# Router scores spread over the partitions by two small transfers instead of TensorE transposes, with fillers moved

**Profiler page.** One profiled execution on the slowest core, in us unless ns is written; L12 is line 12 of the kernel. 1 busy time (PEld: TensorE's weight loads), 2 busy tenths in 40 slices (PEclk: granted clock), 3 DMA queues, 4 the chain that ended last, 5 costly groups with the idle time before them and its releaser, 6 DMA issues.

```text
span 930.4 us, 23364 instructions
## 1 busy us (share of the span) xinstructions
PE 830.4 (89%) x8914; PEld 631.8 (68%) x8914; DVE 571.5 (61%) x1658; ACT 613.5 (66%) x1738; POOL 260.2 (28%) x324
## 2 busy tenths in 40 slices
PE   5779689999989999999989999899989999799785
PEld 2446456678766877678766877677767876677574
DVE  6656743785558646775658646784668645543634
ACT  1168465688568875787568866787668865688332
POOL 3420232221341133322342133323332043100533
PEclk9979789999999999999999999999999999999878
DMA  8220002200131003200131013200130012100100
GB/s 315 71 85 25 24 29 81 64 2 2 64 97 36 1 30 104 64 2 12 60 100 28 1 36 98 64 2 24 47 103 24 2 41 78 44 1 2 62 2 23
DMA packets 32477, 45.32 MB, mean 49 GB/s; under 512 B 3928, under 2 KB 26720, under 8 KB 32368
## 3 DMA queue, kind: packets, MB, share of 16 engines
q1 hardware_dynamic: 26944, 31.24, 10.4%
q0 software_dynamic: 4608, 12.59, 4.1%
q10 hardware_dynamic: 816, 0.00, 0.0%
HBM read 28.85 MB, written 14.97 MB: 47 GB/s over the span
## 4 chain that ended last, share of the span: by engine, by line
PE 67%; DVE 13%; ACT 8%; another core or an unknown queue 5%; issue 4%; DMA 1%; SPq 0%; POOL 0%; DVEq 0%; ACTq 0%; POOLq 0%
PE ps_unit L986 26%; PE ps_y L1099 8%; PE ps_unit L1036 6%; PE ps_turned L1150 6%; PE ps_scores L1124 4%; PE ps_turned L1170 4%; PE ps_unit L1041 3%; PE ps_turned L1185 3%; ACT probs L920 2%; PE ps_scores L1133 2%; DVE row_min L1413 1%; ACT probs L930 1%; DVE hn L1388 1%; DMA late<-in_L_wmod 1%
## 5 line engine op out<-in xcount | busy, mean ns | idle before, releaser
L920 ACT ACTIVATE probs<-ps_scores,row_min 128x192 f32<-128x192 f32 (+2 forms) x384 | 160.9, 424 | 109.0 <-DVE row_min L1413 62.8
L930 ACT ACTIVATE probs<-probs,row_inv 128x192 f32<-128x192 f32 (+2 forms) x384 | 155.4, 456 | 0.0
L1413 DVE TENSOR_REDUCE row_min<-ps_scores 128x2 f32<-128x512 f32 (+1 forms) x128 | 78.8, 616 | 109.1 <-remote 54.3
L1150 PEld LDWEIGHTS ps_turned<-ident,probs 64*128 64x128 f32 x1280 | 56.6, 140 | 96.8 <-issue 91.8
L986 PE MATMUL ps_unit<-xT,wqkv 128*128 128x512 f32 x384 | 112.6, 432 | 4.4 <-POOL xT L736 4.4
L1150 PE MATMUL ps_turned<-ident,probs 64*128 64x64 f32 x1280 | 81.8, 239 | 38.6 <-DVE loT L1430 28.5
L1099 PE MATMUL ps_y<-wprojT,hid_parts 128*128 128x256 f32 x768 | 106.0, 287 | 3.0 <-issue 2.8
L1099 PEld LDWEIGHTS ps_y<-wprojT,hid_parts 128*128 128x128 f32 x768 | 98.3, 192 | 12.4 <-issue 8.0
L986 PEld LDWEIGHTS ps_unit<-xT,wqkv 128*128 128x128 f32 x384 | 73.3, 199 | 26.1 <-issue 11.9
L986 PE MATMUL ps_unit<-h_parts,wfcT 128*128 128x512 f32 x336 | 90.2, 403 | 0.6 <-DVE h_parts L1349 0.6
L938 ACT ACTIVATE probsT<-ps_turned 128x384 f32<-128x384 f32 x128 | 61.8, 483 | 36.5 <-PE ps_turned L1175 24.5
(11 more groups left out here) (169 smaller groups left out, 1648.7 us busy)
## 6 DMA issues: line engine op xcount, KB each, us to landing
xa<-in_L_attn_x SPq DMA_DIRECT2D x8, 512.0 KB, 4.5
routed<-sorted_rows SPq DMA_DIRECT2D x16, 256.0 KB, 3.0
lx<-in_L_attn_x SPq DMA_DIRECT2D x8, 512.0 KB, 3.9
out_x<-spikes SPq DMA_DIRECT2D x16, 256.0 KB, 2.3
routed_out<-late SPq DMA_DIRECT2D x8, 256.0 KB, 2.1
full<-mod_rows SPq DMA_DIRECT2D x7, 256.0 KB, 4.3
sorted_rows<-hn,rank POOLq DMA_INDIRECT x64
gate_a<-mod_rows SPq DMA_DIRECT2D x8, 128.0 KB
```

The source lines that it names most:

```text
L920: ins = act.activation(probs[:, probs_buffer(n), probs_columns(s, part)], ps_scores[:, part, lo:hi], ACT.Exp, bias=row_min[:, n % 3, part: ...
L930: ins = act.activation(rows, rows, ACT.Identity, scale=row_inv[:, n % 3, part:part + 1])
L1150: ins = pe.transpose(ps_pT[:, c, i * W:(i + 1) * W], probs[rows, probs_buffer(n), run * P:(run + 1) * P], ident[rows, rows])
L1413: ins = dve.tensor_reduce(row_min[:, n % 3, :], ps_scores[:, :, lo:hi], AX.X, ALU.min)
```

**Timings so far.**

| | us |
|---|---|
| median of 3 runs | 933.65 (931.61 to 934.07) |
| the profiled execution: its own time / its span | 932.62 / 930.4 |
| TensorE (PE) busy | 830.4 (89%) |
| ScalarE (ACT) busy | 613.5 (66%) |
| VectorE (DVE) busy | 571.5 (61%) |
| GpSimd (POOL) busy | 260.2 (28%) |
| granted TensorE clock, mean | 0.962 |

**Task.**

```python
scores = einsum('bnd,d->bn', x, rt)        # one score per token, for rt_q and for rt_kv
idx    = argsort(scores)                   # the last 256 are routed
rq     = take_along_axis(x, iq[:, :, None], 1)
```

**Patch.** For all iterations but the setup, `SR` is gone from TensorE and ScalarE. The SyncE queue stores the score column to memory (512 elements of 4 bytes), waits, and loads it back as a row to all 128 partitions; VectorE's compare waits for that load. The filler tables of the first, the middle and the last iterations are also rewritten: the first gets tables of its own, and units change slots in the other two.

```diff
+            def spread_score(segment, b, r):
+                sp.wait_ge(score_ready, 2 * b + 3 + r)
+                sp.dma_start(score_rows[r].rearrange("(t p) -> p t", p=P), score[:, r, :],
+                             allow_slow_non_contiguous=True).then_inc(score_stored, 16)
+                sp.wait_ge(score_stored, 32 * b + 16 * r + 16)
+                sp.wait_ge(compared, 2 * b + 2 + r)
+                if segment != "first" and r == 0:
+                    seal_waits(sp)
+                    wait_drained(sp, segment, b, ("HO", 0), ("HO", 1))
+                seal_waits(sp)
+                sp.dma_start(score_row, score_rows[r].partition_broadcast(P)).then_inc(row_loaded, 16)
...
                 sp.dma_start(lx[:, :, :], batch(x, b)).then_inc(lx_loaded, 16)
+                if not first and not last:
+                    spread_score(segment, b, 0)
+                    spread_score(segment, b, 1)
...
                 if tiles.start == 0:
-                    wait_drained(dve, segment, n - 1, ("SR", r))
+                    if segment == "start":
+                        wait_drained(dve, segment, n - 1, ("SR", r))
+                    else:
+                        dve.wait_ge(row_loaded, 32 * (n - 1) + 16 * r + 16)
...
 SLOT_UNITS = {
...
-    1: [("HO", 0), ("HT", 0)],
+    1: [("HT", 0), ("HO", 0)],
...
-    12: [("FD", 1), ("SR", 0), ("FC", 2), ("YA", 0), ("YA", 1)],
+    12: [("FD", 1), ("FC", 2), ("YA", 0), ("YA", 1)],
...
-    14: [("SR", 1), ("FD", 3), ("FC", 4), ("YA", 2), ("YA", 3)],
-    15: [("FD", 4), ("HK", 1), ("FC", 5), ("ZT", 0)],
-    16: [("YA", 4), ("FD", 5), ("HQ", 1), ("FC", 6)],
-    17: [("FD", 6), ("YA", 5), ("ZT", 1), ("FC", 7)],
-    18: [("RK", 1), ("YA", 6), ("NK", 0), ("FD", 7)],
-    19: [("NV", 0), ("YA", 7)],
-    20: [("LO", 0), ("NV", 2)],
-    21: [("LO", 1), ("NQ", 0)],
-    22: [("NV", 1)],
-    23: [("LO", 2), ("NQ", 1)],
+    14: [("FD", 3), ("FC", 4), ("YA", 2), ("YA", 3)],
+    15: [("FD", 4), ("HQ", 1), ("FC", 5), ("ZT", 0)],
+    16: [("YA", 4), ("FD", 5), ("FC", 6), ("HK", 1)],
+    17: [("YA", 5), ("FD", 6), ("RK", 1), ("ZT", 1), ("FC", 7)],
+    18: [("YA", 6), ("FD", 7), ("NQ", 0), ("YA", 7)],
+    19: [("NV", 0), ("LO", 0)],
+    20: [("NK", 0)],
+    21: [("LO", 1)],
+    22: [("NV", 2)],
+    23: [("LO", 2), ("NV", 1), ("NQ", 1)],
...
-POOL_SLOTS = {"rstd1": 3, "gather": 3, "rstd3": 7, "rstd2": 11, "norm_rows": 13, "scatter0": 17, "scatter1": 18}
-LAST_POOL_SLOTS = {"gather": 1, "rstd3": 6, "tail_gather": 20}
+POOL_SLOTS = {"rstd1": 3, "gather": 3, "rstd3": 8, "rstd2": 11, "norm_rows": 11, "scatter0": 18, "scatter1": 19}
+LAST_POOL_SLOTS = {"gather": 0, "rstd3": 7, "tail_gather": 21}
+FIRST_UNITS = {
...
+    8: [("WF", 0), ("HV", 0)],
+    9: [("WF", 3), ("HQ", 0), ("HV", 1)],
+    10: [("HK", 0)],
+    11: [("WF", 1), ("WP", 0)],
+    12: [("WP", 1), ("WP", 2)],
+    13: [("RK", 0), ("WP", 3)],
...
+    15: [("ZT", 0), ("WF", 2)],
...
```

More of the change, by code:

```diff
@@ L87 @@
 LAST_UNITS = {
-    0: [("K", 1), ("HT", 0), ("HT", 1)],
-    1: [("V", 3), ("HO", 0), ("HO", 1), ("LO", 3)],
-    3: [("HK", 0)],
+    0: [("V", 3), ("HT", 0)],
+    1: [("HT", 1), ("LO", 3), ("K", 1), ("HO", 1), ("HO", 0)],
+    2: [("HK", 0)],
     4: [("HQ", 0), ("HV", 1)],
-    6: [("HQ", 1)],
-    7: [("HV", 0)],
+    6: [("HK", 1)],
+    7: [("HV", 0), ("HQ", 1)],
     8: [("Z3", 0), ("Z3", 1)],
-    9: [("HK", 1), ("FC", 0)],
-    10: [("FD", 0), ("FC", 1), ("Q", 2)],
+    9: [("FC", 0)],
+    10: [("K", 2), ("FD", 0), ("FC", 1)],
     11: [("YA", 0), ("FD", 1)],
-    12: [("FC", 2), ("K", 2), ("FD", 2), ("YA", 1), ("FC", 3), ("YA", 2)],
-    13: [("FD", 3), ("Q", 3), ("K", 3)],
+    12: [("FC", 2), ("YA", 1), ("FD", 2), ("FC", 3), ("YA", 2)],
+    13: [("FD", 3), ("Q", 3), ("K", 3), ("Q", 2)],
     14: [("FC", 4), ("FD", 4)],
     15: [("FC", 5), ("FD", 5), ("YA", 3)],
-    16: [("YA", 4), ("FC", 6), ("YA", 5)],
-    17: [("FD", 6), ("FC", 7)],
-    18: [("FD", 7), ("HX", 0), ("HX", 1)],
+    16: [("YA", 4), ("FC", 6)],
+    17: [("FD", 6), ("FC", 7), ("YA", 5), ("HX", 0)],
+    18: [("FD", 7), ("HX", 1)],
     19: [("YA", 6), ("YA", 7)],
@@ L111 @@
 ROW_STAGES = {
-    1: ["stats1a"],
-    2: ["stats1b"],
+    2: ["stats1a", "stats1b"],
     3: ["center_a"],
@@ L138 @@
 }
-POOL_SLOTS = {"rstd1": 3, "gather": 3, "rstd3": 7, "rstd2": 11, "norm_rows": 13, "scatter0": 17, "scatter1": 18}
-LAST_POOL_SLOTS = {"gather": 1, "rstd3": 6, "tail_gather": 20}
[L142 to L145, removed]
+POOL_SLOTS = {"rstd1": 3, "gather": 3, "rstd3": 8, "rstd2": 11, "norm_rows": 11, "scatter0": 18, "scatter1": 19}
+LAST_POOL_SLOTS = {"gather": 0, "rstd3": 7, "tail_gather": 21}
+FIRST_UNITS = {
+    1: [("K", 1), ("K", 2), ("HT", 0)],
+    2: [("V", 3), ("Q", 2)],
+    5: [("Q", 3)],
+    6: [("HT", 1), ("K", 3)],
+    8: [("WF", 0), ("HV", 0)],
[4 more added lines that the diff above has]
+    13: [("RK", 0), ("WP", 3)],
+    14: [("HK", 1)],
+    15: [("ZT", 0), ("WF", 2)],
+    16: [("HQ", 1)],
+    17: [("RK", 1), ("ZT", 1)],
+    18: [("LO", 0), ("NK", 0)],
+    19: [("NV", 2), ("NV", 0)],
+    20: [("NQ", 0)],
+    21: [("LO", 1), ("NQ", 1)],
+    22: [("NV", 1)],
+    23: [("LO", 2)],
+}
+FIRST_ROWS = {
+    1: ["stats1a", "low0"],
+    2: ["stats1b", "low1"],
+    3: ["center_a"],
+    4: ["center_b"],
+    5: ["modulate"],
+    9: ["stats2"],
+    10: ["router0"],
+    11: ["router1"],
+    12: ["compare0a", "compare0b"],
+    14: ["norm2", "compare1a"],
+    16: ["compare1b"],
+}
+FIRST_POOL_SLOTS = {"rstd1": 2, "gather": 3, "rstd2": 11, "norm_rows": 14, "scatter0": 16, "scatter1": 18}
+FIRST_WEIGHTS = [u for units in FIRST_UNITS.values() for u in units if u[0] in ("WF", "WP")]
 PROJECTED_AHEAD = [("NQ", 1), ("NV", 0), ("NV", 1), ("NV", 2)]
 def slot_units(slot, first, last):
[L153 to L156, removed]
+    return (FIRST_UNITS if first else LAST_UNITS if last else SLOT_UNITS).get(slot, [])
 def slot_at(position, last):
@@ L275, in adaln_block_kernel @@
         sorted_rows = [nc.dram_tensor(f"sorted_rows{r}", [N, D], F32, kind="Internal").ap() for r in range(2)]
+        score_rows = nc.dram_tensor("score_rows", [2, N], F32, kind="Internal").ap()
         routed_out = nc.dram_tensor("routed_out", [N, D], F32, kind="Internal").ap()
@@ L423, in adaln_block_kernel @@
         score_ready = sem("score_ready")
+        score_stored = sem("score_stored")
+        row_loaded = sem("row_loaded")
         z_ready = sem("z_ready")
@@ L761, in iteration @@
                         unit(segment, b, u)
-                    at = LAST_POOL_SLOTS if last else POOL_SLOTS
+                    at = FIRST_POOL_SLOTS if first else LAST_POOL_SLOTS if last else POOL_SLOTS
                     if not last and s == at["rstd1"]:
@@ L873, in unit @@
                     ps, free = drain(segment, b, u)
-                    if i == 1 or segment != "start":
-                        act.wait_ge(compared, 2 * b + 2 + i)
+                    if i == 1:
+                        act.wait_ge(compared, 1)
                     act.activation(score_row, ps[:, :], ACT.Copy).then_inc(free, 1)
@@ L995, in unit @@
                     return
-                if segment == "first" and u in (("HV", 0), ("HV", 1)):
+                if segment == "first" and kind in ("HQ", "HK", "HV"):
                     pe.wait_ge(low_made, LOW_PARTS)
@@ L1062, in unit @@
                 elif kind == "SR":
-                    pe.wait_ge(score_ready, 2 * b + 3 + i)
+                    pe.wait_ge(score_ready, 1 + i)
                     for t in range(T):
@@ L1489, in stages @@
             def stages(segment, b, s, first, last):
-                for name in (LAST_ROWS if last else ROW_STAGES).get(s, []):
-                    if name == "add" and not first:
+                for name in (FIRST_ROWS if first else LAST_ROWS if last else ROW_STAGES).get(s, []):
+                    if name in ("low0", "low1"):
+                        routed_weights(int(name[-1]))
+                    elif name == "add":
                         add_rows(b - 1)
-                    elif name in ("stats3a", "stats3b") and not first:
+                    elif name in ("stats3a", "stats3b"):
                         stats3(b - 1, tiles=TILE_HALVES[name[-1]])
-                    elif name == "norm3" and not first:
+                    elif name == "norm3":
                         third_norm(b - 1)
-                    elif name[0] == "y" and not first:
+                    elif name[0] == "y":
                         neuron(b, int(name[1]), int(name[2]))
@@ L1517, in iteration @@
                     n = SLOTS * b + s
-                    if first and s in (2, 3):
-                        routed_weights(s - 2)
                     if not (last and s + 1 >= SLOTS):
```

**Forecast.** The prediction took TensorE to bound the loop: 933.65 - 8.1 us of removed transposes gave about 925.5 us, with round-trip waits mostly hidden and 1 us gained from moved fillers. It predicted 925 us, range 915 to 937 us.

**Effect.** New time over old: 1.082, so slower.

The kernel with the change takes 1009.88 us (median of 8 runs, 1008.0 to 1012.64) against 933.74 us before (931.26 to 935.0): 1.082 times as long, 95% interval 1.0803 to 1.0838. The profiled execution took 1013.95 us, its span is 1011.9 us.

What follows compares the result with a forecast made beforehand.

Steps and rivals of the forecast that it cites:

- What bounds the loop, and where the transposes lie: Middle slots: TensorE bounds the loop; both groups of score transposes, 0.58 us each, lie in its chain of waits.
- The store's time: Store of 512 separate score elements, ahead of VectorE's compare: estimated at 2.1 to 3.0 us, like 256 KB transfers.
- The load's time: Load of the score row to 128 partitions: 256 KB, put at 2.1 to 3.0 us after issue.
- The room for the round trip: First router, last score to VectorE's first compare: about 5.5 us before the round trip delays VectorE.
- the prediction's sum: Store plus load ahead of the compare: 4.2 to 6.0 us, a wait up to half a microsecond per iteration.
- The strongest way to a slower time: Store 3 us later, VectorE stalled, TensorE starved in seven iterations: 21 us lost, about 946 us; slower by over 0.3%: 0.18.
- the second router more room: Second router's score round trip: said to have more room than the first router's; no size given.
- The moved fillers: Fillers beside the remaining VectorE and ScalarE waits: a small gain, 1 us over all iterations.
- The gain of 8.1 us: TensorE, middle slots: two transpose groups fewer in each of seven iterations, 14 x 0.58 = 8.1 us saved.

**Why the prediction was wrong.**

The main cause of the outcome is the store of the score column. It writes 512 elements of 4 bytes that are neighbours in memory. The load that waits for it was issued only 9.1 to 13.4 us after it, although in the iteration looked at the store's packets were on record within some 2 us. VectorE, which takes its comparison of the scores with the row of all scores in its order, then stood still for the row for 78.9 us in the whole execution, and TensorE behind it; the time rose by 76 us. With the transposes put back in place of the store and load, and the rest of the change kept, the kernel took 940.75 us (930.34 us before on that chip); with the store and load alone put into the kernel before, 991.38 us (934.35 us before).

- **What bounds the loop, and where the transposes lie.** The prediction said that TensorE bounds it and that the two groups of transposes, 0.58 us each, lie in the chain. The trace before shows that, and the transposes are gone after.
- **The store's time is the step that failed.** The prediction put it at 2.1 to 3.0 us, from the rows of stores and loads of 256 KB. Those move rows of 1 KB; this one moves single elements side by side. The queue waited 10.3 us for it on average. The same 512 elements, stored into a spare tensor 64 bytes apart or 512, landed in 2.7 and 2.4 us. When the column was first turned by one transpose, so that the store wrote 4 runs of 512 bytes, the next transfer was issued 1.3 to 1.7 us after it in the iteration looked at. So neither the number of packets nor the way through memory is slow, but neighbouring elements written one by one; that the spare tensor is not read is the one other difference. The Trainium skill, "DMA: Bandwidth & Descriptors", section "Specifications", says that below 512 bytes the DMA engines read, modify and write. That fits elements that share a piece of memory waiting for one another, a mechanism that no run here shows; taken as a price for every small write it would not agree with the 2.7 us of single elements 64 bytes apart, and the measurement decides.
- **The load's time was put too low as well.** The prediction gave it the same 2.1 to 3.0 us. It landed in 5.0 us (median) in the changed kernel, and in 3.1 to 3.2 us where the stores were of the other kinds; why the two differ stays open. The kernel before already had a load of this form, one row of 512 elements to all 128 partitions, issued behind a load of 512 KB. With its 4.3 us the sum would have been 6.4 to 7.3 us, more than the room of 5.5 us. From the page before (issue, engine, count, KB each, median us to landing):

```profile
full<-mod_rows SPq DMA_DIRECT2D x7, 256.0 KB, 4.3
```

- **The room for the round trip** was read rightly, about 5.5 us between the last score and the comparison. With the store of 4 runs, store and load together took 4.7 us, within the 4.2 to 6.0 us of the prediction's sum. With the store of neighbours and the load behind it, one round trip, among the longest, measured 12.31 + 3.58 = 15.9 us, and VectorE waited 10.33 us.
- **The strongest way to a slower time** in the prediction was a store 3 us later, VectorE standing still in its order and TensorE out of turned probabilities. VectorE did stand still, but the store was 7 to 8 us later, and TensorE stopped at the rank counting, which takes VectorE's comparisons. The prediction also gave the second router more room. The two stores follow one another in the queue, so the second comparison waited too, 2.69 us in the iteration looked at.
- **What the stall sets off was not in the sum.** In the iteration looked at TensorE stood still for 9 us, and from about 453 to 463 us, the second half of that stand and 6 us of work behind it, its granted clock was 0.50 (1.2 GHz). Six matmuls of the network's first layer took 2.86 us there, against 1.39 us at the higher level. TensorE was busy 5.60 us in that stretch, so about half of it, 2.8 us, is an estimate of what the clock added; each of the six loop iterations has such a stretch.
- **The moved fillers** were given a small gain of 1 us. With the new tables and the transposes put back, the kernel took 1.0121 of the time before: they cost about 10 us. Of the 11.8 us that a loop iteration got longer, 1.9 are theirs (105.4 against 103.5 us); the store and load alone, on the old tables, added 8.4 us (111.9 us); the remaining 1.5 us came only with both. The loss of the new tables lies mostly where the clock is low: four of the five loop iterations measured have 3.4 us at a granted clock of 0.50, and TensorE is busy 99.7 us in them against 98.0 us before; the other one, without that stretch, took 104.1 us. Ahead of the fall TensorE had stood 2.05 us for VectorE, where the kernel before stood 0.46 us; but the iteration without a fall has that stand too, so it alone does not explain the fall. Which of the moves brings it was not isolated.
- **The gain of 8.1 us never showed.** With the old tables, one transpose in place of four, the small copy and the store of 4 runs, the kernel took 1.0122 of before. VectorE still waited 2.53 us for the row in the iteration looked at and TensorE 1.1 us behind it, and there too the clock fell to 0.50 for 3.4 us in each loop iteration: TensorE was busy 99.4 us, against 98.0 us before. A kernel with no score transposes and no wait for the row was not run, so what the transposes alone are worth stays open.

**What to carry to other kernels.**

Price a store by how its elements lie in memory, not by its bytes or its packets alone: 2 KB as neighbouring single elements took about four times as long as the same elements spread out, and far longer than 4 runs of 512 bytes. Before a value is sent through memory to save a fraction of a microsecond on the busy engine, lay the whole round trip (store, its completion, load) beside the time between the value and its first use. An engine that takes its work in order can make the others wait behind it: here, from 450.4 us until the row arrived at 453.95 us, no engine worked. Look at the granted clock behind a stall as well, as TensorE paid for it again there. Try a change of the schedule and a change of the mechanism apart from each other: here both cost time, and the change as a whole does not show how much each did.

**What the runs showed of the hardware.**

A store can be over on the DMA engines long before it is done: the records showed its packets in some 2 us, no DMA activity from 440.0 to 450.3 us, and the completion only after that. Single elements of 4 bytes, 512 of them from 128 partitions, took 9.1 to 13.4 us to memory as neighbours (7.5 to 12.2 us with the old tables), 2.7 us 64 bytes apart and 2.4 us 512 bytes apart. The load of 256 KB to 128 partitions landed in 5.0 and 4.7 us (medians) in the two kernels with a store of neighbouring elements, and in 3.1 to 3.2 us where the stores were of the other kinds. In the changed kernel the granted clock of TensorE was 0.50 for 10 us in each loop iteration, where TensorE stood still for 6.7 to 9.1 us. In the two kernels that lost 1.2% it was 0.50 for 3.4 us in nine of ten loop iterations, behind stands of 2.0 or 1.1 us; the loop of the kernel before had stands of up to 1.4 us and no such stretch, so the length of one stand does not settle it.
